# Five router groups of 5, 4, 2, 3 and 2 pairs in place of six in the second layer of a cross-attention and mixture-of-experts kernel

## The chip, the cores and the metric

One NeuronCore of a Trainium2 chip runs the kernel alone. The metric is the device time of one execution in microseconds (us). TensorE (PE in the profile; PEld are its weight loads) multiplies matrices, VectorE (DVE) and ScalarE (ACT) work elementwise, GpSimd (POOL) does small arithmetic and issues the indirect DMAs, SyncE (SP) issues plain DMAs. The engines run their own instruction streams in order and wait for each other by semaphores.

## The reference

Two layers over x (32 batches of 128 tokens, 128 features). Each adds gated cross-attention (16 heads of 8) to a context and then a gated mixture of 8 experts. The change touches the router of layer 2, in which each token goes to its two best experts:

```
x = x + tanh(g_xattn[1]) * xattn(layernorm(x), ctx, Wq, Wkv)
xt = layernorm(x).reshape(4096, 128)
probs = softmax(xt @ gate_w.T)                 # 8 experts
top_w, top_i = top_k(probs, 2)
top_w = top_w / (top_w.sum(-1) + 1e-9)
out_all = gelu(xt @ w1 + b1) @ w2 + b2         # hidden size 512
x = x + tanh(g_ffn[1]) * (out_all[top_i] * top_w).sum(1)
```

## The kernel before

The batches are worked on in 16 pairs. The attention of a layer is a software pipeline of slots, `pair_slots`: in slot p the pair p is in its middle, p + 4 is entering, and the pairs before are being finished. In each slot there are eight units; unit u begins with four score matmuls for maxima (L937), which VectorE reduces (`maxima`, L1397), and has one score matmul (L920), which ScalarE exponentiates (L730). All other work of a slot is placed between these units by hand, on each engine.

In layer 2 the router runs inside the attention. `GROUPS` gives (first pair, pairs) of its groups. When the last pair L of a group has its logits, in slot L + 4, VectorE takes the steps 0 to 11, 13 and 14 of `choose` (best and second-best expert of each token, a mask per batch, and the place of each token among its expert's rows) in the eight units as `STEPS` says. TensorE counts the masks in between (`rank_group`, n + 2 matmuls for n batches) and ScalarE takes one exponential (`shares`). In slot L + 5, unit 4, VectorE takes the six steps `WEIGHTS`, after which the rows can go out. The last two groups are routed after slot 16 in `drain`, between the first expert tiles. A step's instruction works on n x 8 columns, or on n.

GpSimd then sends each row twice (once per chosen expert) into the DRAM tensor `dispatched`: `dispatch` (L645) is one indirect DMA of 128 rows, two for each batch. The first `IN_SLOTS` groups are sent in the slots, in portions written out in `stores`. In a slot GpSimd sends one dispatch at its start, then does the small arithmetic of the statistics (`deviations`, L588 to L591, and L610, L611), and then sends up to six, gated by the score count:

```
for unit, (k, b) in zip(range(7 - len(gated), 7), gated):
    pool.wait_ge(s_banks, 8 * a.g - 4 + unit + 1)
    dispatch(k, b)
```

A group's first portion ("newer") goes last in its slot, behind a wait for the weights. In slot 16 two go first, then the deviations, then the rest. The last two groups go in one row each (`rest_of_stores`), 12 and 8 dispatches.

The experts' tiles take 256 rows of one expert. The first `EARLY` (11) tiles are filled from the groups up to `EARLY_GROUP`, 9 pairs in all; SP waits for the stores of these groups (`SCAT`) and for the table before it loads the first tile (L526). Per tile, TensorE transposes the rows (L899), multiplies into hidden (L1191) and back (L1213, which waits until VectorE has read the last result, L1824); GpSimd scatters the result (L690). Finished rows come back to the tokens in chunks, one per group (`CHUNKS`): SP loads both copies (L545, L546) some tiles later, VectorE adds them up and to x (`combine`, L1845, L1848), SP stores.

Of the kernel before, what the change touches and what calls it, by code (L numbers as in the profile page):

```python
# [44 lines left out]
LOW_BITS = BITS * (ROUNDS - HIGH)  # L45
GROUPS = ((0, 3), (3, 3), (6, 3), (9, 2), (11, 3), (14, 2))
NB = 6
NEEDED = len(GROUPS) + 1
EARLY_GROUP = 2
IN_SLOTS = 4  # L50
EARLY = -(-(sum(GROUPS[EARLY_GROUP]) * 4 * P - E * (TILE - 1)) // TILE)
# [131 lines left out]
def program(nc, at, x_in, ctx_in, gates_in, wsq_in, wg_in, vec_in, w0_in, w1_in, const_in,  # L183
# [9 lines left out]
    with ExitStack() as ctx:  # L193
# [123 lines left out]
        ST, MB, PF, PG, PA, PO = bank[0:2], bank[2:4], bank[4], bank[5], bank[6], bank[7]  # L317
        RANKS = (PO, PO, PO, PO, PA, PO)

# [242 lines left out]
        def _(pool):  # L562
# [85 lines left out]
            def stores(p):  # L648

                todo = []  # L650
                for k in range(IN_SLOTS):
                    d = Group(k)
                    turn = p - d.last - 5
                    if turn in (0, 1, 2):
                        ends = ((0, 2, 7, 12), (0, 2, 7, 12), (0, 2, 8, 12), (0, 4, 8, 8))[k]
                        todo += [(i % 2, d.b + i // 2) for i in range(ends[turn], ends[turn + 1])]
                return todo
# [22 lines left out]
            def second_experts():  # L680
                rest_of_stores(4, 0, 3)
                deviations(LAST)
                rest_of_stores(4, 3, 12)
                for i in range(TILES[1]):
                    a = Tile(1, i)
                    if i == 1:
                        rest_of_stores(5, 0, 8)
                    pool.wait_ge(y_scaled, i + 1)
                    for c in range(2):
                        pool.indirect_dma_start(ys[1][:, :], bass.IndirectOffsetOnAxis(ap=META_ROW[:, a.f, c:c + 1], axis=0),  # L690
                                                YS[:, a.f, c, :], None).then_inc(SC[a.f], 16)
# [8 lines left out]
        def _(act):  # L700
# [113 lines left out]
            def drain(i):  # L814

                if i == -2:
                    shares(Group(4))  # L820
                    keep_transposed(BEFORE_LAST)
                if i == 0:
                    keep_logits(BEFORE_LAST)
                if i == 1:
                    normalise(LAST)
                if i == 2:
                    keep_transposed(LAST)
                if i == 3:
                    keep_logits(LAST)
                if i == 4:  # L830
                    shares(Group(5))

# [56 lines left out]
        def _(pe):  # L889
# [225 lines left out]
            def drain(i):  # L1115
# [6 lines left out]
                if i == -1:  # L1122
                    pe.wait_ge(av_kept, 2 * PAIRS)
                    pe.wait_ge(g_mask, 5)
                    rank_group(Group(4))
                if i == 0:
# [5 lines left out]
                if i == 5:  # L1132
                    pe.wait_ge(g_mask, 6)
                    pe.wait_ge(o_kept, 2 * PAIRS)
                    rank_group(Group(5))
                    table_counts(1)
# [11 lines left out]
            def expert_layer(layer):  # L1148
# [26 lines left out]
                def slot(tile):  # L1175
# [19 lines left out]
                    if a := tile(-1):  # L1195
# [12 lines left out]
                        else:  # L1208
                            if a.i == 0:
                                pe.wait_ge(g_read, 5)  # L1210
                            for c in range(2):
# [14 lines left out]
        def _(dve):  # L1226
# [120 lines left out]
            WEIGHTS = (12, 15, 16, 17, 18, 19)  # L1347
# [141 lines left out]
            def drain(i):  # L1489
# [9 lines left out]
                if i == -2:  # L1499
                    steps(4, range(12))  # L1500
                if i == -1:
                    steps(4, (13, 14, *WEIGHTS))
                if i == 0:
# [3 lines left out]
                if i == 4:  # L1507
                    steps(5, range(12))
                if i == 5:
                    steps(5, (13, 14, *WEIGHTS))  # L1510
                if i == 6:
# [386 lines left out]
```

## Time and profile before

| | us |
|---|---|
| median of 3 runs | 743.63 (742.41 to 745.63) |
| profiled execution | 743.77 |
| its span in the profile | 742.1 |
| attention of layer 2, slots 4 to 13 | 402.33 to 510.42 |
| steady expert tiles of layer 2 | 608 to 717 |

The profile is of one execution on the chip. In a timeline, a row has the start and the duration in us, the engine and line, what is written from what, and in brackets how long the engine was idle before and what released it. In a table of stretches, each engine has its busy time and its count of instructions. The chain is the work that ended last, followed back from the last instruction. Matmuls are pipelined and the ends of them are modelled; idle time of an engine that is not the bottleneck costs nothing.

### The profile page before, as it was taken

The numbers are of one execution on the slowest core, as the hardware profiler recorded it, in microseconds if no ns is written. First come the engines' busy times: TensorE is split into PE (matmuls) and PEld (weight loads), VectorE is DVE, ScalarE is ACT, GpSimd is POOL, SyncE is SP. The second block draws the span as 40 slices with busy tenths as digits, with TensorE's granted clock in tenths as the row PEclk, the third lists the DMA queues.
The fourth block names the chain that finished last, engine by engine and source line by source line (L and its number), as shares of the span: only waits on it lengthen the run. The fifth ranks groups of instructions, "written<-read, shape, count | busy, mean of one in ns | idle before, by whom it ended". The sixth has DMA issues, their size and how long they took to land.

```text
span 742.1 us, 17427 instructions
## 1 busy us (share of the span) xinstructions
PE 566.1 (76%) x5765; PEld 461.6 (62%) x5765; DVE 489.9 (66%) x1575; ACT 378.8 (51%) x940; POOL 307.6 (41%) x431
## 2 busy tenths in 40 slices
PE   6789999998711058795679988986876749999991
PEld 4667777776510047685457766654655639999991
DVE  5889889986367944435879998977752523336442
ACT  2167777776532023331356765755544426666670
POOL 5512223311200056637642236555655554455553
PEclk8899999999955559999899999999777959999997
DMA  5344444441010013334454555331022112244523
GB/s 168 100 116 130 142 131 117 132 127 39 22 66 1 1 39 87 86 86 126 134 159 124 169 162 153 97 112 50 32 60 69 56 41 73 73 138 144 156 84 110
DMA packets 99864, 72.59 MB, mean 98 GB/s; under 512 B 13272, under 2 KB 93272, under 8 KB 99752
## 3 DMA queue, kind: packets, MB, share of 16 engines
q1 hardware_dynamic: 88496, 53.64, 25.0%
q0 software_dynamic: 6816, 14.10, 6.4%
q10 hardware_dynamic: 4464, 3.73, 1.8%
q8 instruction: 48, 0.79, 0.4%
q14 instruction: 40, 0.33, 0.1%
HBM read 42.14 MB, written 29.85 MB: 97 GB/s over the span
## 4 chain that ended last, share of the span: by engine, by line
PE 57%; issue 11%; DVE 11%; ACT 8%; POOL 4%; DMA 3%; another core or an unknown queue 3%; SPq 1%; POOLq 0%; ACTq 0%; DVEq 0%
PE bank L1191 11%; PE bank L1213 9%; PE bank L899 8%; PE bank L1059 7%; PE bank L920 6%; PE bank L937 6%; PE bank L1205 3%; DVE PT L1706 2%; ACT OT L783 2%; ACT PT L730 2%; POOL dispatched L645 2%; PE bank L1021 1%; PE bank L981 1%; DVE MX L1397 1%
## 5 line engine op out<-in xcount | busy, mean ns | idle before, releaser
L730 ACT ACTIVATE PT<-bank 128x512 f32<-128x512 f32 x256 | 152.2, 598 | 120.1 <-PE bank L920 105.3
L1397 DVE TENSOR_REDUCE MX<-bank 128x4 f32<-128x512 f32 x256 | 172.9, 681 | 34.9 <-PE bank L937 28.3
L937 PE MATMUL bank<-KS,QS_N 96*128 96x128 f16 x1024 | 103.5, 225 | 16.1 <-DVE MX L1397 8.3
L1191 PE MATMUL bank<-XGT,XT_HL_WR 128*128 128x256 f32 (+1 forms) x468 | 102.8, 358 | 7.4 <-ACT XGT L856 7.2
L690 POOL DMA_INDIRECT returned<-PT,META_ROW x78 | 77.3, 991 | 66.6 <-ACT PT L880 51.3
L937 PEld LDWEIGHTS bank<-KS,QS_N 96*128 96x128 f16 x1024 | 76.4, 102 | 40.8 <-issue 16.3
L920 PE MATMUL bank<-QS_N,KS 98*128 98x512 f16 x256 | 100.7, 398 | 0.9 <-ACT PT L730 0.4
L1213 PE MATMUL bank<-WALL,HT 128*128 x624 | 79.8, 283 | 23.2 <-DVE PT L1824 15.2
L1213 PEld LDWEIGHTS bank<-WALL,HT 128*128 128x128 f32 x624 | 78.6, 199 | 26.5 <-issue 24.5
L1191 PEld LDWEIGHTS bank<-XGT,XT_HL_WR 128*128 128x128 f32 x468 | 80.4, 200 | 16.4 <-ACT XGT L856 9.1
L645 POOL DMA_INDIRECT dispatched<-N,SLOT x64 | 63.4, 991 | 54.7 <-DVE N L1337 28.1
L1059 PE MATMUL bank<-PT,VA 128*32 128x128 f32 x2048 | 74.5, 290 | 4.2 <-ACT PT L730 4.2
L856 ACT ACTIVATE XGT<-bank 128x128 f32<-128x128 f32 (+1 forms) x78 | 25.8, 331 | 96.4 <-PE bank L899 77.6
L673 POOL DMA_INDIRECT PT<-normed,LIST x39 | 38.7, 991 | 78.4 <-DVE LIST L1774 59.1
L1059 PEld LDWEIGHTS bank<-PT,VA 128*32 128x32 f32 x2048 | 55.6, 115 | 24.1 <-issue 14.0
L1824 DVE TENSOR_TENSOR PT<-bank,WALL 128x256 f32<-128x256 f32 x39 | 16.6, 425 | 81.4 <-PE bank L1213 53.7
L1799 DVE COPY XT_HL_WR<-WALL 128x512 f32 (+1 forms) x78 | 35.5, 456 | 51.5 <-PE bank L1205 24.2
L869 ACT ACTIVATE HT<-bank,XT_HL_WR 128x256 f32<-128x256 f32 x156 | 61.4, 472 | 5.6 <-remote 3.8
L588 POOL TENSOR_SCALAR MINUS<-MV_N 128x2 f32<-128x2 f32 x32 | 7.6, 238 | 128.2 <-DVE MV_N L1269 127.6
L640 POOL DMA_INDIRECT HT<-returned,SLOT x32 | 31.6, 989 | 18.9 <-DMA returned<-PT 10.3
L899 PE MATMUL bank<-CONST,OT 128*128 128x128 f32 x128 | 22.5, 302 | 20.1 <-ACT OT L783 18.5
L899 PEld LDWEIGHTS bank<-CONST,OT 128*128 128x128 f32 x128 | 14.5, 148 | 29.9 <-ACT OT L783 28.0
(244 smaller groups left out, 1028.7 us busy)
## 6 DMA issues: line engine op xcount, KB each, us to landing
spread<-XT_HL_WR SPq DMA_DIRECT2D x96, 128.0 KB
QS_N<-spread SPq DMA_DIRECT2D x128, 48.0 KB
KS<-spread SPq DMA_DIRECT2D x32, 192.0 KB
PT<-dispatched SPq DMA_DIRECT2D x39, 132.0 KB
WALL<-in_w SPq DMA_DIRECT2D x8, 578.0 KB
CT<-in_ctx SPq DMA_DIRECT2D x32, 128.0 KB
returned<-PT SPq DMA_DIRECT2D x39, 64.0 KB
WALL<-in_w ACTq DMA_DIRECT2D x8, 256.0 KB, 2.8
```

The source lines that it names most:

```text
L645: pool.indirect_dma_start(xs[:, :], bass.IndirectOffsetOnAxis(ap=SLOT[:, k, b:b + 1], axis=0), N[:, b, :], None).then_inc(SCAT[d.k], 16)
L673: pool.indirect_dma_start(XG6[:, i % 6, 0:D], None, normed[:, :], bass.IndirectOffsetOnAxis(ap=LIST[:, i:i + 1], axis=0)).then_inc(XA[i % ...
L690: pool.indirect_dma_start(ys[1][:, :], bass.IndirectOffsetOnAxis(ap=META_ROW[:, a.f, c:c + 1], axis=0), YS[:, a.f, c, :], None).then_inc(S ...
L730: nc.scalar.activation(PT[:, c, 4 * g:4 * g + 4, :].rearrange("p j q -> p (j q)"), ST[i % 2][:, :], ACT.Exp, scale=SCALE[layer]).then_inc( ...
L869: last = nc.scalar.activation(HT[:, a.u, m, :], bank[2 * a.u + m // 2][:, TILE * (m % 2):TILE * (m % 2) + TILE], ACT.Gelu, bias=WR[:, a.t, ...
L899: return nc.tensor.transpose(to, of, ident[0:n, 0:n])
L920: nc.tensor.matmul(ST[i % 2][:, :].rearrange("p (j q) -> p j q", j=J), KS[0:98, x.r, g, c * P:(c + 1) * P], QS[0:98, x.r, J * g:J * g + J, ...
L937: last = nc.tensor.matmul(MB[i % 2][:, j * P:(j + 1) * P], QS[0:96, m.r, J * g + j, c * P:(c + 1) * P], KS[0:96, m.r, g, c * P:(c + 1) * P ...
L1059: last = nc.tensor.matmul(PA[32 * g:32 * g + 32, 256 * c + P * (j // 2):256 * c + P * (j // 2) + P], VA[:, b.r, c, head(g, j), :], PT[:, c ...
L1191: last = nc.tensor.matmul(bank[2 * a.u + m // 2][:, n * (m % 2):n * (m % 2) + n], WR[:, a.t, m * P:(m + 1) * P], XGT[:, a.u, 0:n], start=T ...
L1213: last = nc.tensor.matmul(PA[:, c * D:(c + 1) * D], HT[:, a.u, m, c * P:(c + 1) * P], WALL[:, bass.ds(r + (W1COLS[1] + m * D), D)], start= ...
L1397: V.tensor_reduce(out=MX[:, m.u, 2 * J * g + c:2 * J * (g + 1):2], in_=MB[i % 2][:, :].rearrange("p (j k) -> p j k", j=J), op=ALU.max, axi ...
```

## The change

Layer 2's router takes five groups of 5, 4, 2, 3 and 2 pairs. The pairs of the last three groups, and so their slots, are those of the last three before. The first nine pairs, which are the early list, were three groups and are two; their routing moves from slots 6, 9 and 12 to slots 8 and 12, their weights from slots 7, 10 and 13 to slots 9 and 13. Three groups in place of four are sent in the slots. Dispatches in slots 7 to 16 are now 0, 0, 2, 6, 6, 6, 3, 7, 8, 6; they were 2, 5, 5, 2, 5, 5, 2, 6, 8, 4. Buffers and a constant are widened to ten batches. Chunks of returned rows follow the groups: 10, 8, 4, 6 and 4 batches in place of 6, 6, 6, 4, 6 and 4. `EARLY` stays 11.

```diff
-GROUPS = ((0, 3), (3, 3), (6, 3), (9, 2), (11, 3), (14, 2))
-NB = 6
+GROUPS = ((0, 5), (5, 4), (9, 2), (11, 3), (14, 2))
+NB = 10
 NEEDED = len(GROUPS) + 1
-EARLY_GROUP = 2
-IN_SLOTS = 4
+EARLY_GROUP = 1
+IN_SLOTS = 3
...
-        RANKS = (PO, PO, PO, PO, PA, PO)
+        RANKS = (PO, PO, PO, PA, PO)
...
                     turn = p - d.last - 5
-                    if turn in (0, 1, 2):
-                        ends = ((0, 2, 7, 12), (0, 2, 7, 12), (0, 2, 8, 12), (0, 4, 8, 8))[k]
+                    if turn in (0, 1, 2, 3):
+                        ends = ((0, 2, 8, 14, 20), (0, 3, 10, 15, 16), (0, 3, 8, 8, 8))[k]
                         todo += [(i % 2, d.b + i // 2) for i in range(ends[turn], ends[turn + 1])]
...
-                rest_of_stores(4, 0, 3)
+                rest_of_stores(3, 0, 3)
                 deviations(LAST)
-                rest_of_stores(4, 3, 12)
+                rest_of_stores(3, 3, 12)
...
-                        rest_of_stores(5, 0, 8)
+                        rest_of_stores(4, 0, 8)
```

The other lines of the diff only renumber the last two groups (4 and 5 become 3 and 4) in the `drain` functions and waits.

## Rows read from the trace of the kernel before

**Rows 1.** Page, part 1: busy time, share of span, instructions.

```profile
PE 566.1 (76%) x5765; PEld 461.6 (62%) x5765; DVE 489.9 (66%) x1575; ACT 378.8 (51%) x940; POOL 307.6 (41%) x431
```

**Rows 2.** Busy times by stretch (PE, PEld, DVE, ACT, POOL; clock; DMA), expert stage.

```profile
608.00:717.00 109.00, 109.00 (x758) 102.69 (x758) 50.91 (x217) 72.57 (x203) 56.12 (x57) 0.99 0.36 108
```

**Rows 3.** Chain that ended last: start, us, what.

```profile
531.75 0.96 POOL dispatched L645
...
539.34 0.96 POOL dispatched L645
...
588.82 14.99 another core or an unknown queue
```

**Rows 4.** Busy times as in rows 2, layer 2's slots 4, 6 to 9, 11, 12.

```profile
402.33:411.81 9.48, 9.08 (x127) 6.83 (x126) 9.04 (x26) 7.12 (x16) 2.29 (x6) 1.00 0.46 143
...
421.28:432.70 11.42, 9.87 (x142) 7.49 (x140) 11.08 (x40) 7.70 (x18) 2.29 (x6) 1.00 0.58 161
432.70:442.75 10.05, 9.38 (x126) 6.75 (x125) 9.67 (x32) 7.32 (x17) 4.35 (x8) 1.00 0.49 146
442.75:454.33 11.58, 9.43 (x122) 6.97 (x120) 8.90 (x27) 6.49 (x15) 7.69 (x13) 0.93 0.69 205
454.33:466.52 12.19, 10.64 (x140) 8.07 (x139) 11.43 (x39) 7.50 (x18) 7.08 (x10) 0.93 0.39 118
...
476.57:487.91 11.34, 9.21 (x122) 6.74 (x120) 8.91 (x27) 6.49 (x15) 7.52 (x12) 0.95 0.39 115
487.91:500.30 12.39, 10.96 (x140) 8.13 (x138) 10.54 (x33) 7.49 (x18) 6.15 (x9) 0.91 0.32 93
```

**Rows 5.** GpSimd's timeline: start, us, instruction, [idle before <- releaser].

```profile
447.05 1.07 POOL L645 DMA_INDIRECT dispatched<-N,SLOT  x1 [0.19 <-issue]
...
449.69 0.96 POOL L645 DMA_INDIRECT dispatched<-N,SLOT  x1 [0.30 <-issue]
...
492.68 0.96 POOL L645 DMA_INDIRECT dispatched<-N,SLOT  x1 [2.06 <-PE bank L920]
...
512.37 1.09 POOL L645 DMA_INDIRECT dispatched<-N,SLOT  x1 [0.17 <-issue]
...
517.56 0.96 POOL L645 DMA_INDIRECT dispatched<-N,SLOT  x1 [0.30 <-issue]
...
528.56 1.09 POOL L645 DMA_INDIRECT dispatched<-N,SLOT  x1 [0.87 <-PE bank L920]
...
555.75 1.09 POOL L645 DMA_INDIRECT dispatched<-N,SLOT  x1 [0.17 <-issue]
...
568.52 0.96 POOL L690 DMA_INDIRECT returned<-PT,META_ROW  x1 [0.30 <-issue]
```

**Rows 6.** ScalarE's timeline: first scores after three rows of dispatches.

```profile
451.54 0.60 ACT L730 ACTIVATE PT<-bank 128x512 f32<-128x512 f32 x1 [2.07 <-PE bank L920]
...
520.27 0.60 ACT L730 ACTIVATE PT<-bank 128x512 f32<-128x512 f32 x1 [3.71 <-PE bank L920]
...
541.87 0.60 ACT L730 ACTIVATE PT<-bank 128x512 f32<-128x512 f32 x1 [5.54 <-remote]
```

**Rows 7.** VectorE's timeline: first and last of twelve steps, waits, sums.

```profile
542.67 0.20 DVE L1281 TENSOR_REDUCE TOP<-LG 128x6 f32<-128x48 f32 x1 [3.81 <-ACT LG L807]
...
545.53 0.25 DVE L1315 TENSOR_REDUCE MASKG<-MASKG 128x8 bf16<-128x56 bf16 x1
...
569.35 0.42 DVE L1824 TENSOR_TENSOR PT<-bank,WALL 128x256 f32<-128x256 f32 x1 [9.48 <-remote]
...
574.29 0.18 DVE L1281 TENSOR_REDUCE TOP<-LG 128x4 f32<-128x32 f32 x1
...
576.93 0.23 DVE L1315 TENSOR_REDUCE MASKG<-MASKG 128x8 bf16<-128x40 bf16 x1
...
676.82 1.94 DVE L1848 SCALAR_TENSOR_TENSOR X<-QS_N,GATES,X 128x768 f32<-128x768 f32 x2
```

**Rows 8.** SP's timeline: the first load of expert rows in layer 2.

```profile
542.91 0.40 SPq L526 DMA_DIRECT2D PT<-dispatched  x1
```

More of the change, by code:

```diff
@@ L819, in drain @@
                 if i == -2:
-                    shares(Group(4))
+                    shares(Group(3))
                     keep_transposed(BEFORE_LAST)
@@ L830, in drain @@
                 if i == 4:
-                    shares(Group(5))
+                    shares(Group(4))
             def values_of(a):
@@ L1123, in drain @@
                     pe.wait_ge(av_kept, 2 * PAIRS)
-                    pe.wait_ge(g_mask, 5)
-                    rank_group(Group(4))
+                    pe.wait_ge(g_mask, 4)
+                    rank_group(Group(3))
                 if i == 0:
@@ L1132, in drain @@
                 if i == 5:
-                    pe.wait_ge(g_mask, 6)
+                    pe.wait_ge(g_mask, 5)
                     pe.wait_ge(o_kept, 2 * PAIRS)
-                    rank_group(Group(5))
+                    rank_group(Group(4))
                     table_counts(1)
@@ L1209, in slot @@
                             if a.i == 0:
-                                pe.wait_ge(g_read, 5)
+                                pe.wait_ge(g_read, 4)
                             for c in range(2):
@@ L1499, in drain @@
                 if i == -2:
-                    steps(4, range(12))
+                    steps(3, range(12))
                 if i == -1:
-                    steps(4, (13, 14, *WEIGHTS))
+                    steps(3, (13, 14, *WEIGHTS))
                 if i == 0:
@@ L1507, in drain @@
                 if i == 4:
-                    steps(5, range(12))
+                    steps(4, range(12))
                 if i == 5:
-                    steps(5, (13, 14, *WEIGHTS))
+                    steps(4, (13, 14, *WEIGHTS))
                 if i == 6:
```

## The prediction

> **What bounds the kernel now.** First part 1 of the page: TensorE is busy for 76% of the span and VectorE for 66%, an average over stages with different limits [rows 1]. So I went on to the chain that ended last, stage by stage. In the experts of layer 2, between 608 and 717 us, TensorE is busy for the whole 109 us; whatever VectorE or SP do there is hidden as long as it stays in its gaps [rows 2]. Before that stage the chain runs through GpSimd: seven indirect stores from 531.75 to 540.30, one every 1.27 us, are on it, and for the 14.99 us up to 603.81 the chain finds nobody at work [rows 3]. In the attention of layer 2 the chain changes hands within every slot, so there I read the length of whole slots, from the first maximum of one (L1397) to that of the next.
>
> A plain slot, slot 4, takes 9.48 us [rows 4]. Slot 6, in which the first group is routed (steps 0 to 11, 13 and 14 on VectorE), takes 11.42: 1.94 more. Slot 7, with the weights of that group and its first two dispatches, takes 10.05: 0.57 more. Slots 8 and 11 route nothing, but GpSimd sends five dispatches in each, and they take 11.58 and 11.34: 2.10 and 1.86 more. Slots 9 and 12 route and dispatch five: 12.19 and 12.39, or 0.77 and 0.97 above slot 6 [rows 4]. So a dispatch costs some 0.4 us in a slot without routing and under 0.2 in one with it, and dispatches are the second cost of these slots beside routing.
>
> How they cost is seen in slot 8. Three dispatches go back to back from 447.05 to 450.65 [rows 5]; ScalarE has waited 2.07 us for a score from TensorE when it goes on at 451.54 [rows 6]. In slot 14 five go back to back from 512.37 to 518.52 and the same wait is 3.71 us; after the row up to 540.30 it is 5.54, and behind the eleven stores that go from 555.75 to 569.48 VectorE waits 9.48 us for TensorE [rows 5, 7]. While GpSimd sends indirect stores in an unbroken row, TensorE's signals come late, and the longer the row, the later. Two more in the row cost 3.71 - 2.07 = 1.64, or 0.82 each; eight more cost 9.48 - 2.07 = 7.41, or 0.93 each [rows 6, 7]. The step of a row itself, 1.27 us, is the upper bound, and nothing the lower one (the signals may be late for another reason than the row). I call this price x and take 0.82, from the row nearest in length.
>
> **The change part by part.**
>
> *One routing chain less.* Layer 2 routes 3, 3 and 3 pairs before; after, 5 and 4. The remaining groups keep their pairs and slots, as does the early list of nine pairs. The chain of slots 6 and 7 goes, 1.94 + 0.57 = 2.51 us, along with TensorE's eight rank matmuls and one exponential that lie inside those slots. The two that are left are wider. Twelve steps on four batches took from 574.29 to 577.16, on six from 542.67 to 545.78: 2.87 against 3.11, which is 0.01 us per step and batch [rows 7]. Four and two batches more, 20 steps: 6 x 20 x 0.01 = 1.20 if all of it is exposed, nothing if the maxima between hide it. I take all. Net: **-1.31** (ends -2.51 and -1.31). Ranking the wider groups takes 12 and 10 matmuls in place of three times 8; it lies in the same slots and goes with the 1.94.
>
> *Dispatches moved, none dropped.* There are 44 in the slots before and after. Slots 7 to 12 had 2, 5, 5, 2, 5, 5; now slots 9 to 12 have 2, 6, 6, 6. At the old five per slot, the excess for dispatches falls from 2.10 + 1.86 + 0.77 + 0.97 = 5.70 to twice 1.98 and once 0.97 = 4.93: **-0.77**. This is because two plain slots and one routing slot carry what two and two did. The sixth then comes on top. In slots 10 and 11 GpSimd has no gap: in slot 8 the first gated one starts 0.19 us after the instruction before it [rows 5], so the row goes from three to four: x each. In slot 12 GpSimd waited 2.06 us for a score before 492.68 [rows 5], room for one more: nothing (at worst x; I leave that in the range).
>
> *Slots 13 and 14.* Three in place of two and seven in place of six, again rows that get longer by one: x each.
>
> *Slots 15 and 16.* What GpSimd sends between the routing of slot 15 and the deviations of slot 16 is nine behind the leading one, before (3 gated, 4 new, 2) and after (4, 3, 2). But one moves ahead of the gate at 531.75, into 0.87 us of waiting before 528.56 [rows 5], so the row of seven that ends at 540.30 [rows 3] gets six. It costs 1.27 less, of which 1.27 - 0.87 = 0.40 may come back: **-0.87** (ends -1.27 and 0). TensorE goes on when that row is over: ScalarE's wait ends at 541.87 [rows 6]. After the deviations come four dispatches in place of two. On GpSimd itself they fall into its wait for the weights of the next-to-last group; but TensorE's last values, transposes and rank fall in there, and by the same reading the row holds them: 2 x. All that follows, the last two groups' stores above all, starts from that rank.
>
> *The last early dispatch.* Of these nine it was the third and becomes the eighth, behind three of the next group, and SP waits for it before it loads the first expert rows. The eighth was issued one step before 539.34, at 538.07, and the load went out at 542.91, over 4 us later [rows 3, 8], so I put nothing.
>
> *Returned rows.* Chunks of ten and eight batches stand for six, six and six; the last three are as before, and so is the tail. VectorE combined the first two chunks back to back, two instructions on 768 elements in 1.94 us at 676.82, and TensorE stayed busy [rows 2, 7]. One on 1280 would take at most 0.97 x 10 / 6 = 1.62. Nothing; uncovered, the chunk of eight would cost at most 2 x 0.97 x 2 / 6 = 0.65 more than one of six. The two loads and one store saved, and 32 columns more of constants, are hidden too.
>
> **The sum.** -1.31 - 0.77 - 0.87 = -2.95, plus six places where a row gets longer (10, 11, 13, 14, twice in 16): -2.95 + 6x. With x = 0.82 it is **+1.97 us**. The profiled execution took 743.77 us (span 742.1), 0.14 above the median, so I start from 743.77: **745.7 us**. A difference under about 0.5%, 3.7 us, can't be told from no change here.
>
> **A rule weighed against the row.** The row is slot 14 against slot 8: two more in the row, 1.64 us more waiting [rows 5, 6]. The Trainium skill, page "DMA: Bandwidth & Descriptors", section "Anatomy of one DMA", says that a DMA issued by GpSimd has a fixed cost that is nearly all completion latency, and that one "can emit a lot of descriptors before the incremental cost shows up". By that, lengthening a row is free and the time would be the first rival's, 740.8; by the row, at 0.82 us each, it is 745.7, and I go by the row.
>
> **The rivals.**
>
> *Rows are free (x = 0).* TensorE is late once per slot with dispatches whatever their number, say because something of its own falls there. For it: slots 8 and 11, with the same five, differ by 0.24 us, and a slot pays about 2 us for any row. Against it: 2.07 and 3.71 for three and five. Time: 743.77 - 2.95 = 740.8; if the wider steps are hidden as well, -2.51 - 0.77 - 0.87 = -4.15, 739.6. The Trainium skill's rule above would give this.
>
> *Every further dispatch holds TensorE for its whole step (x = 1.27).* The place is the unbroken rows of slots 10, 11, 13, 14 and 16. For it: in the row of eleven nothing moves on TensorE's side until it ends. Against it: 0.82 and 0.93. Time: -2.95 + 7.62 = +4.67, 748.4. It decides (slower by over 3.7) from x = (3.7 + 2.95) / 6 = 1.11 on.
>
> *The routing was not on the path.* Then slots 6 and 7 stay at 11.42 and 10.05 without the chain, and -1.31 becomes +1.20: with x = 0.82 the sum is +4.48, 748.3. Against it: slot 4, with the same maxima and no routing, took 9.48.
>
> *The late early dispatch starts the expert rows late.* Only if TensorE is released over 2 us sooner than now; each further step would cost 1.27. Worth 1 to 2 us, 746 to 748.
>
> **How the numbers follow.** Forecast (x from 0.4 to 1.1, 743.2 to 747.4): 0.52. Rows free: 0.21. Full price: 0.19. Routing off the path: 0.04. Late early dispatch: 0.04. The low end, 740.8, is the free case's own time, which leaves about half of it out; the high end, 748.5, takes in the full price. Faster by over 3.7 us needs the free case with the wider steps hidden: 0.09, and 0.06 for fewer waits than I count in the shorter late row, 0.15. Slower: most of the full price and of the fourth and fifth cases, and a little of the forecast, 0.25. No change: 0.60.
>
> **What the changed profile would show.** Slots 6 and 7 at about 9.5 us; slot 8 at 11.4 to 12.3; slots 10 and 11 at 11.5 + x; ScalarE's wait in slot 14 at 3.71 + x; six in the row that ends before the deviations of slot 16; the first store of the next-to-last group moved by the sum. Wrong if slot 10 or 11 is no longer than slot 8 was, if the wait in slot 14 does not grow, or if the rank after the last four dispatches is not late by about 2 x.

## The result and the profile after

The changed kernel takes 748.3 us (median of 29 executions, 741.07 to 754.68), the kernel before, beside it, 743.87 us (29 executions). The ratio is 1.0058, with a 95% interval of 1.0036 to 1.0079: 4.3 us slower, from 2.7 to 5.9. The sign of the forecast (745.7 us, or 1.97 slower) was right and its range held the time, 0.2 us inside the upper end; the size was short by 2.3 us of the difference. What was measured is nearest to the rival in which every further dispatch costs its whole step (748.4). Against the bound of 0.5% (3.7 us) it lies just on the slower side, which had a chance of 0.25 against 0.60 for no change, with an interval that reaches over the bound.

The profiled execution took 740.9 us (span 739.0), among the shortest of its kernel, so its total says nothing. A second profiled execution of the same kernel took 749.44 us; a second one of the kernel before took 748.08, 4.3 more than the first, and of that 4.2 lie ahead of slot 6, where nothing was changed, and 0.1 behind. So I compare stages, from slot 6 on, and use two executions of each kernel where I can.

First the page of the changed kernel, part 1, as in [rows 1]: TensorE's busy time is the same, VectorE's 2.9 us less.

```profile
PE 565.5 (77%) x5763; PEld 459.6 (62%) x5763; DVE 487.0 (66%) x1553; ACT 378.6 (51%) x939; POOL 306.2 (41%) x431
```

Then its slots 6 to 13 (start and end of the slot, its length, busy times, the granted clock behind POOL, DMA share, GB/s), which answer to [rows 4].

```profile
417.91:427.38 9.47, 9.07 (x127) 6.82 (x126) 9.03 (x25) 7.12 (x16) 2.29 (x6) 1.00 0.64 182
427.38:436.85 9.47, 9.08 (x127) 6.83 (x126) 9.03 (x26) 7.12 (x16) 2.29 (x6) 1.00 0.57 165
436.85:448.87 12.02, 10.12 (x146) 7.63 (x144) 11.68 (x40) 7.79 (x18) 2.32 (x7) 1.00 0.56 157
448.87:458.99 10.12, 9.16 (x125) 6.71 (x125) 9.74 (x31) 7.26 (x17) 4.32 (x8) 1.00 0.45 139
458.99:471.93 12.94, 9.43 (x122) 6.97 (x120) 8.91 (x27) 6.49 (x15) 8.64 (x14) 0.91 0.37 106
471.93:485.05 13.12, 11.59 (x128) 8.49 (x127) 9.21 (x24) 7.09 (x16) 8.00 (x11) 0.83 0.37 103
485.05:497.46 12.41, 9.73 (x141) 7.40 (x139) 10.49 (x34) 7.68 (x18) 7.27 (x10) 1.00 0.36 99
497.46:507.66 10.20, 8.18 (x128) 5.99 (x131) 8.25 (x24) 6.09 (x15) 4.51 (x8) 1.00 0.21 61
```

Slots 6 and 7 are now plain ones, 9.47 us each. Slots 8 and 9, with the first group of five pairs, take 12.02 and 10.12. Slots 10 and 11, with six dispatches each, take 12.94 and 13.12. The second execution repeats all of this but slot 13; its slots 10, 11 and 13:

```profile
464.39:477.35 12.96, 9.44 (x122) 6.95 (x120) 8.92 (x27) 6.49 (x15) 8.62 (x14) 0.91 0.37 106
477.35:490.56 13.21, 11.62 (x128) 8.49 (x127) 9.23 (x24) 7.09 (x16) 7.97 (x11) 0.83 0.37 103
...
503.08:515.17 12.09, 9.48 (x125) 6.75 (x123) 8.26 (x24) 6.74 (x15) 4.38 (x7) 0.89 0.17 52
```

GpSimd's timeline of the changed kernel (start, us, instruction, idle time before it and what ended it) shows four gated dispatches in a row in slot 10, six in the row ahead of the deviations of slot 16, four behind them, and the first stores of the last two groups, as in [rows 5].

```profile
463.30 1.07 POOL L645 DMA_INDIRECT dispatched<-N,SLOT  x1 [0.19 <-issue]
...
467.20 0.96 POOL L645 DMA_INDIRECT dispatched<-N,SLOT  x1 [0.30 <-issue]
...
530.33 0.96 POOL L645 DMA_INDIRECT dispatched<-N,SLOT  x1 [0.99 <-remote]
...
536.65 0.96 POOL L645 DMA_INDIRECT dispatched<-N,SLOT  x1 [0.30 <-issue]
...
539.92 1.10 POOL L645 DMA_INDIRECT dispatched<-N,SLOT  x1 [0.17 <-issue]
...
543.86 0.96 POOL L645 DMA_INDIRECT dispatched<-N,SLOT  x1 [0.30 <-issue]
550.32 0.96 POOL L645 DMA_INDIRECT dispatched<-N,SLOT  x1 [5.50 <-DVE N L1337]
...
579.18 0.96 POOL L645 DMA_INDIRECT dispatched<-N,SLOT  x1 [9.45 <-DVE N L1337]
```

ScalarE's timeline shows the waits behind those rows, as in [rows 6]: behind the four of slot 10, the six of slot 14, the six ahead of the deviations and the four behind them.

```profile
469.14 0.60 ACT L730 ACTIVATE PT<-bank 128x512 f32<-128x512 f32 x1 [3.42 <-remote]
...
518.13 0.60 ACT L730 ACTIVATE PT<-bank 128x512 f32<-128x512 f32 x1 [4.29 <-remote]
...
539.09 0.60 ACT L730 ACTIVATE PT<-bank 128x512 f32<-128x512 f32 x1 [3.61 <-PE bank L920]
...
545.66 0.60 ACT L783 ACTIVATE OT<-bank 128x512 f32<-128x512 f32 x1 [5.41 <-remote]
```

SP's first load of expert rows, as in [rows 8], and the expert stage, as in [rows 2], in which TensorE is busy throughout as before:

```profile
540.11 2.90 SPq L526 DMA_DIRECT2D PT<-dispatched  x3
```

```profile
605.00:715.00 110.00, 110.00 (x768) 103.97 (x768) 51.81 (x222) 72.60 (x204) 56.98 (x59) 1.00 0.36 108
```

The same by stage; before is [rows 4], [rows 8] and the trace, and the column of the prediction holds its terms put into their stages. "Store" is the first store of the next-to-last group (550.34 in the kernel before), "last store" that of the last group (581.23).

| stage, us | before | predicted change | change, first execution | change, second |
|---|---|---|---|---|
| slots 6 and 7 | 21.47 | -2.51 | -2.53 | -2.53 |
| slots 8 and 9 | 23.78 | -1.51 | -1.64 | -1.63 |
| slots 10 and 11 | 21.39 | +3.17 | +4.67 | +4.78 |
| slot 12 | 12.39 | +0.40 | +0.02 | +0.13 |
| slot 13 | 10.12 | +0.82 | +0.08 | +1.97 |
| slot 14 to the first expert load | 32.49 | -0.05 | -0.04 | +0.48 |
| first expert load to store | 7.43 | +1.64 | +2.78 | +2.31 |
| store to last store | 30.89 | 0 | -2.03 | -0.48 |
| last store to the end | 160.69 | 0 | -0.88 | -1.41 |
| from slot 6 to the end | 320.65 | +1.96 | +0.43 | +3.62 |

(The predicted entries: slots 8 and 9 are the old 6 and 7 with four batches more, 21.47 + 0.80 - 23.78; slots 10 and 11 are twice 9.48 + 1.98 + 0.82, less 21.39; slot 14 to the load is 0.82 - 0.87.) The sum was short in slots 10 and 11, in one execution in slot 13, and behind the late row; part of it came back in the last two stages, which the prediction had at nothing. From slot 6 on the two executions show +0.43 and +3.62, both less than the 4.3 us between the many executions of the two kernels: the stages place the larger losses and gains, but two executions don't add up to the whole.

### The profile page after: what moved, and what is told of

Same layout as the page of the kernel before. It is cut to its first block, busy times and chain, and to the rows that moved or that the text cites. A ratio compares the mean times of both kernels' runs of the same rounds, so it can differ in the third digit from the quotient of the medians.

```text
span 739.0 us, 17381 instructions
## 1 busy us (share of the span) xinstructions
PE 565.5 (77%) x5763; PEld 459.6 (62%) x5763; DVE 487.0 (66%) x1553; ACT 378.6 (51%) x939; POOL 306.2 (41%) x431
## 4 chain that ended last, share of the span: by engine, by line
PE 51%; DVE 14%; issue 10%; ACT 10%; another core or an unknown queue 6%; DMA 4%; POOL 2%; SPq 2%; POOLq 0%; DVEq 0%; ACTq 0%
PE bank L1191 11%; PE bank L1213 8%; PE bank L899 8%; PE bank L1059 5%; PE bank L920 5%; PE bank L937 5%; PE bank L1205 3%; DVE MX L1397 2%; ACT OT L783 2%; ACT PT L730 2%; DVE PT L1706 2%; PE bank L1021 1%; ACT XT_HL_WR L763 1%; DVE XN L1436 1%
## 5 line engine op out<-in xcount | busy, mean ns | idle before, releaser
L920 PE MATMUL bank<-QS_N,KS 98*128 98x512 f16 x256 | 100.2, 395 | 1.3 <-DMA QS_N<-MH 0.9
```

Source lines behind the costliest of these rows:

```text
L920: nc.tensor.matmul(ST[i % 2][:, :].rearrange("p (j q) -> p j q", j=J), KS[0:98, x.r, g, c * P:(c + 1) * P], QS[0:98, x.r, J * g:J * g + J, ...
```

## The experiments

The runs were on several chips; the kernel before, beside them, had medians of 743.1, 750.5, 743.4 (one execution) and 751.5 us, in the order of the four groups of runs. So totals are compared as ratios to it, and places by their stage in the profile.

### The two kernels again

No edit.

> The kernel before, unchanged, profiled a second time, to tell what repeats from one execution to the next. Row theory (each dispatch added to an unbroken row on GpSimd holds TensorE's signals longer): slots 8 and 11 within 0.3 us of 11.6 and 11.3, slot 14's ScalarE wait within 0.3 of 3.7, since these are set by the order of the work. Chance theory (the measured loss comes from stages that the change does not touch): the same slots differ by 1 us or more from the first profile, and the loss cannot be placed.

Measured: 743.23 us, ratio 0.9981 (0.9944 to 1.0018). Slots 8 and 11 repeated: 11.34 and 11.04 us. ScalarE's wait in slot 14 did not: it was 2.30 us, not 3.71, and a second one behind it was 2.40. There a gate held GpSimd for 0.69 us behind the first of the five dispatches, so that the unbroken row had four. The stage from slot 14 to the first expert load took 32.54 us all the same (32.49). So the wait on which x was built is not set by the order of the work alone, and 1.4 us less of it gave no time back.

> The changed kernel, profiled a second time. Row theory: slots 6 and 7 at 9.5 us, slots 10 and 11 at 12.9 to 13.1 as in its first profile (11.6 and 11.3 for five dispatches), slot 14's wait near 4.5, and the next-to-last group's first store again about 2.5 to 3 us further behind the first expert load than in the kernel before (10.2 against 7.4). Chance theory: slots 10 and 11 fall back to about 11.5 and the gap between first load and first store differs from 10.2 by over 1 us.

Measured: 747.34 us, ratio 1.0048 (1.0021 to 1.0076). The loss is there again, and this execution's stages are the table's last column. Slot 13 took 10.20 in one execution of the changed kernel and 12.09 in the other; in the five later runs whose slots 12 and 13 send the same dispatches it took 11.5 to 12.9 us. So it is usually some 2 us longer than before, not 0.1. That this is the price of its third dispatch is not shown: in the run with six in the kernel before, slot 13 sends two as ever and took 11.70.

### Five in place of six

```diff
-if turn in (0, 1, 2, 3):
-    ends = ((0, 2, 8, 14, 20), (0, 3, 10, 15, 16), (0, 3, 8, 8, 8))[k]
+if turn in (0, 1, 2, 3, 4):
+    ends = ((0, 2, 7, 12, 18, 20), (0, 3, 10, 15, 16, 16), (0, 3, 8, 8, 8, 8))[k]
```

> The changed kernel with five dispatches in slots 10 and 11 in place of six; the two left over go in slot 13 (five there in place of three). Slots 12 and 14 to 16 unchanged. Row theory: slots 10 and 11 at 11.3 to 11.7 in place of 13, slot 13 longer by 0.5 to 1.5; in sum 1 to 2.5 us faster than the changed kernel. Theory that a row costs the same whatever its length: slots 10 and 11 stay at 13, or were 13 by chance; in sum no gain.

Measured: 749.63 us, ratio 1.0067 (1.0038 to 1.0096): not faster than the changed kernel. Its slots 10, 11, 12 and 13:

```profile
463.76:475.32 11.56, 9.42 (x122) 6.97 (x120) 8.91 (x26) 6.49 (x15) 7.67 (x13) 0.92 0.39 113
475.32:486.97 11.65, 10.02 (x128) 7.46 (x127) 9.21 (x25) 7.09 (x16) 7.05 (x10) 0.94 0.39 111
486.97:499.93 12.96, 11.48 (x141) 8.50 (x139) 10.39 (x35) 7.57 (x18) 7.29 (x10) 0.87 0.34 95
499.93:508.70 8.77, 7.30 (x115) 5.55 (x115) 8.14 (x24) 5.95 (x14) 4.05 (x7) 1.00 0.24 64
```

Slots 10 and 11 fell from 12.95 and 13.2 to 11.56 and 11.65, the lengths of the old slots with five. So a sixth dispatch makes each of them 1.4 to 1.6 us longer, and without it a plain slot has the price that the prediction gave to five (9.48 + 1.98 = 11.46). The time was lost again later: from the start of slot 14 to the first expert load it took 35.5 us in place of 32.5 to 33.0, and from store to last store 32.8 in place of 28.9 to 30.4. The expectation held for slots 10 and 11; slot 13, with two more dispatches, got shorter (8.77) and not longer, and the total did not fall. Whether the two that moved cost the later time is not shown.

### Two late dispatches in place of four

```diff
-ends = ((0, 2, 8, 14, 20), (0, 3, 10, 15, 16), (0, 3, 8, 8, 8))[k]
+ends = ((0, 2, 8, 14, 20), (0, 5, 12, 16, 16), (0, 4, 8, 8, 8))[k]
```

> The changed kernel with slots 15 and 16 as in the kernel before (8 and 4 dispatches, two after the deviations in place of four); the two moved ones go in slot 13 (five in place of three). Late-row theory (the four dispatches of slot 16 delay TensorE's last values and the rank, and with them the stores of the last two groups): the next-to-last group's first store comes 7.4 us after the first expert load in place of 10.2, slot 13 is 0.5 to 1.5 longer, and the sum is 1.5 to 3 us faster than the changed kernel. Rival (a delay there is given back before the steady tiles, since GpSimd's row sets when TensorE goes on): the store comes earlier, but the steady tiles start no earlier, and the sum is within 1 us of the changed kernel.

Measured: 744.7 us, ratio 1.0028 (0.9998 to 1.0057). From the first expert load to the store it took 7.06 us, as in the kernel before (7.43), against 10.2 and 9.7 with four late dispatches. So the late row of four costs 2.3 to 2.8 us at its place, 1.2 to 1.4 for each further dispatch, where 0.82 was put. Slot 13, which now sends five, took 13.80, and part of the gain went there. The total is lower than the changed kernel's, but the two intervals overlap, so a gain in the whole isn't shown.

### Six in the kernel before

```diff
-ends = ((0, 2, 7, 12), (0, 2, 7, 12), (0, 2, 8, 12), (0, 4, 8, 8))[k]
+ends = ((0, 2, 8, 12), (0, 2, 8, 12), (0, 2, 8, 12), (0, 2, 8, 8))[k]
```

> The kernel before with its six groups of three pairs, and nothing changed but where the early dispatches stand: slots 8 and 11 send six in place of five, slots 9 and 12 four in place of five, slot 15 sends six, and slot 16 sends four before and after its routing as in the changed kernel. Row theory (a longer row holds TensorE): slots 8 and 11 go from 11.6 and 11.3 to about 13 us, slots 9 and 12 gain at most 1 us each, the first store of the next-to-last group comes some 2.5 us later after the first expert load (9.7 to 10.2 us in place of 7.4), and the whole is 2 to 5 us slower than before. Rival (the length of slots 10 and 11 of the changed kernel belongs to the regrouping, such as the wider rank or where a wait falls): slots 8 and 11 stay at 11.3 to 11.6 and the whole stays within 1 us of before. Slots 6 and 7 together stay at 21.5 us by both.

Measured: 757.22 us, ratio 1.0102 (1.0049 to 1.0155). Its slots 8, 9, 11 and 12:

```profile
446.44:459.49 13.05, 9.43 (x122) 6.97 (x120) 8.91 (x26) 6.50 (x15) 8.64 (x14) 0.86 0.63 194
459.49:472.44 12.95, 11.48 (x140) 8.64 (x139) 11.34 (x38) 7.49 (x18) 6.12 (x9) 0.87 0.33 96
...
482.49:495.47 12.98, 9.43 (x122) 6.98 (x120) 8.91 (x26) 6.83 (x16) 8.65 (x14) 0.92 0.36 105
495.47:507.56 12.09, 10.61 (x138) 7.97 (x137) 10.24 (x33) 7.49 (x18) 5.07 (x7) 0.92 0.31 90
```

With six groups and nothing regrouped, a plain slot with six dispatches takes 13.05 and 12.98 us, 1.47 and 1.64 more than with five [rows 4]. The store comes 10.9 us after the first expert load in place of 7.4, with four late dispatches as in the changed kernel. Taking one dispatch out of the routing slots 9 and 12 gives nothing back in the one (12.95 against 12.19) and 0.3 in the other (12.09 against 12.39). So the prices come with where the dispatches stand, six in a plain slot and four in the late row, and don't need the wider groups. The kernel was slower by more than was expected.

### Pauses between the dispatches

```diff
 for unit, (k, b) in zip(range(7 - len(gated), 7), gated):
     pool.wait_ge(s_banks, 8 * a.g - 4 + unit + 1)
+    if p in (10, 11, 14) and unit > 7 - len(gated):
+        chain.link(nc.gpsimd.tensor_tensor(out=PAUSE[:, :], in0=const("ones")[:, 0:2], in1=EXPO[:, :], op=ALU.pow))
     dispatch(k, b)
```

> The changed kernel, with an operation of about 0.7 us on GpSimd (a power of two columns, written to a tile that nobody reads) ahead of each gated dispatch of slots 10, 11 and 14. The number of dispatches stays, the rows are broken. Unbroken-row theory: slots 10 and 11 come down from 13 us by 1 us or more and ScalarE's long wait in slot 14 gets shorter. Number theory (each dispatch costs TensorE its part wherever it stands): slots 10 and 11 stay within 0.3 us of 13. Order theory (what matters is when the last dispatch of the slot is sent): they get longer, by up to 0.7 us for each pause, 3 us in all, and so does the whole.

Measured: 759.76 us, ratio 1.0121 (1.0058 to 1.0184); slots 10, 11 and 12 took 9.03, 15.86 and 15.23, 40.12 together against 38.47 in the changed kernel. The step between dispatches rose from 1.27 to 2.1 us, the pauses filling it. ScalarE's and VectorE's timelines at the end of the broken row of slot 10 and behind it:

```profile
481.69 0.60 ACT L733 ACTIVATE PT<-bank 128x512 f32<-128x512 f32 x1 [1.26 <-PE bank L923]
485.07 0.88 ACT L799 ACTIVATE N<-X,OFFSET_N,RSTD_N 128x128 f32<-128x128 f32 x2 [2.78 <-POOL OFFSET_N L592]
```

```profile
487.40 0.60 DVE L1439 TENSOR_SCALAR XN<-X,MV,RSTD 128x128 f32<-128x128 f32 x2 [3.73 <-POOL RSTD L612]
```

In the broken row of slot 10 the wait of 3.42 us for a score is gone; the longest is 1.26. But now the engines wait for GpSimd itself, which comes to the next deviations only behind its last dispatch. The wait behind an unbroken row can be broken up; the time isn't won, as GpSimd's queue has no room for the pauses. The order theory was nearest, by the sum of the slots and by the whole.

### The last two groups' stores among the scatters

```diff
-rest_of_stores(4, 3, 12)
+rest_of_stores(4, 3, 5)
 ...
-    if i == 1:
-        rest_of_stores(5, 0, 8)
 ...     # behind the two scatters of tile i
+    if i < 4:
+        rest_of_stores(4, 5 + 2 * i, min(7 + 2 * i, 12))
+    elif i < 8:
+        rest_of_stores(5, 2 * (i - 4), 2 * (i - 3))
```

The same for the changed kernel, with groups 3 and 4.

> The kernel before, with the stores of the last two groups no longer in rows of nine after the deviations and eight after the first tile, but two at a time among the scatters of the expert tiles of layer 2: five of the next-to-last group before the first tile, two after each of the first four tiles, two of the last group after each of the next four. The order of groups and the number of stores stay. Row theory (TensorE is held while a long row goes on): the first store of the last group no longer ends a stretch of 30.9 us in which TensorE waits 9 and 15 us; the expert tiles start while stores are still to come, and the whole is 5 to 15 us faster. Rival (TensorE is held by the number of indirect transfers still to be sent, or the last group's table is the bound): the tiles wait all the same, and the whole is within 2 us of before or slower.

> The changed kernel with the same regrouping of the last two groups' stores among the scatters of the expert tiles of layer 2 as in the run before. Row theory: faster than the changed kernel by as much as the run before is faster than its base, 5 to 15 us; the difference of the two kernels (3 to 5 us in favour of the kernel before) stays or shrinks, since the late row of four in slot 16 then delays less. Rival: within 2 us of the changed kernel or slower.

Measured: 749.66 us, ratio 1.0022 (0.9984 to 1.0060), and 754.51 us, ratio 1.0051 (1.0020 to 1.0083); the change costs about as much as ever, 4.9 us between the two medians. 5 to 15 us faster was a clear miss. VectorE's timeline of the first of the two (results of the expert tiles):

```profile
562.41 0.42 DVE L1826 TENSOR_TENSOR PT<-bank,WALL 128x256 f32<-128x256 f32 x1 [1.27 <-issue]
572.79 0.42 DVE L1826 TENSOR_TENSOR PT<-bank,WALL 128x256 f32<-128x256 f32 x1 [8.39 <-remote]
...
606.02 0.42 DVE L1826 TENSOR_TENSOR PT<-bank,WALL 128x256 f32<-128x256 f32 x1 [5.51 <-remote]
616.82 0.22 DVE L1808 SCALAR_TENSOR_TENSOR PICK<-PT,STARTF,CONST 128x2 f32<-128x2 f32 x1 [4.87 <-DMA PT<-dispatched]
```

The second tile's result comes at 562.41, 7 us earlier than in [rows 7] (569.35), but then VectorE waits as long as it did behind the row of eleven (8.39 against 9.48), and at the end for rows that are stored late: the last store is issued at 611.48 in place of 590.08. GpSimd sends scatters and stores back to back all the same. So the price there doesn't need eleven stores in one row; what stayed the same is how many indirect transfers GpSimd has to send.

### A ladder of extra stores in empty slots

```diff
+EXTRA = {4: (0, 5, 6), 5: (0, 4, 5, 6), 6: (0, 3, 4, 5, 6), 7: (0, 2, 3, 4, 5, 6)}   # gates by slot; the first has none
 ...     # the first at the slot's start, the others behind their gates
+pool.indirect_dma_start(practice[i][:, :], bass.IndirectOffsetOnAxis(ap=LIST[:, 0:1], axis=0),
+                        CONST[:, 0:ROW], None).then_inc(scat5, 16)
```

> The changed kernel with eighteen indirect stores added that nobody reads: the same 128 rows of 528 bytes as a dispatch, from a constant tile to a scratch tensor, three in slot 4, four in slot 5, five in slot 6 and six in slot 7, where the changed kernel sends nothing and a slot takes 9.47 us. They stand as the kernel's own do: one ahead of the normalisation, the others behind the gates of the last units up to unit 6. Theory (a longer row costs more with each further dispatch): 3 and 4 cost up to 1 us, then 1 to 1.7 us for each further one, so about 10, 10.5, 11.6 and 13 us, the lengths of the real slots with as many. Rival (what lengthens slots 10 and 11 is their place, such as the ranks and the transfers behind real rows): all four slots stay within 1 us of 9.5. Rival (a fixed price for any row, as by the case of free rows in the prediction): all four grow alike.

Measured, timed once: 759.19 us beside 743.42 for the kernel before. Its slots 4 to 7, with three, four, five and six extra stores:

```profile
405.35:415.90 10.55, 9.19 (x128) 6.94 (x127) 9.10 (x25) 7.09 (x16) 5.43 (x9) 1.00 0.49 148
415.90:426.58 10.68, 9.08 (x127) 6.83 (x126) 8.96 (x27) 7.09 (x16) 6.40 (x10) 1.00 0.68 186
426.58:437.58 11.00, 9.21 (x127) 6.85 (x126) 8.96 (x26) 7.09 (x16) 7.35 (x11) 1.00 0.64 194
437.58:450.17 12.59, 10.70 (x127) 7.80 (x126) 9.18 (x27) 7.09 (x16) 8.31 (x12) 0.87 0.49 140
```

Three cost 1.08 us over the 9.47 of an empty slot; the slot with four is 0.13 longer than that, with five 0.32 more, with six 1.59 more. But the last step isn't the price of the sixth by itself: 1.49 of the 1.59 us are busy time of TensorE, 10.70 against 9.21 us for the same 127 matmuls, at a lower granted clock. The clock is low at the start of the slot with six, behind 1.56 us in which TensorE stood idle at the end of the slot with five:

```profile
437.58:440.50 2.92, 2.92 (x40) 2.13 (x38) 2.37 (x10) 1.47 (x3) 2.35 (x5) 0.50 0.27 105
```

That is ahead of the slot's gated stores, the first of which goes at 441.88. So a slot's stores are paid in part in the slot behind it, and as each number stands in one slot only, behind the next smaller one, the ladder can't tell the sixth's price from what the five before it left. What an empty slot leaves to GpSimd is in the waits of slot 7 of the changed kernel (engine, line, what ended the wait: us, times, longest):

```profile
POOL MINUS L588 <- DVE MV_N L1269: 6.0, 1, 6.0
...
POOL VE L610 <- DVE MV L1269: 0.8, 1, 0.8
```

6.8 us: five steps of 1.27 (6.35) fit into it, six (7.6) do not.

### The same ladder with the gates spread

```diff
-EXTRA = {4: (0, 5, 6), 5: (0, 4, 5, 6), 6: (0, 3, 4, 5, 6), 7: (0, 2, 3, 4, 5, 6)}
+EXTRA = {4: (0, 3, 6), 5: (0, 2, 4, 6), 6: (0, 1, 3, 5, 7), 7: (0, 1, 2, 4, 5, 7)}
```

> The same eighteen stores in the same slots, but their gates are spread over the eight units (3, 6; 2, 4, 6; 1, 3, 5, 7; 1, 2, 4, 5, 7 behind the first), so that GpSimd waits between them and, other than with the pauses, does nothing that could hold its own queue. Unbroken-row theory: slots 4 to 6 fall to within 0.5 us of 9.5, slot 7 to under 11.5. Number theory: the four slots are as long as with the gates at the last units, within 0.3 us.

Measured, timed once: 752.9 us. Its slots 4 to 7:

```profile
399.73:409.94 10.21, 9.08 (x127) 6.82 (x126) 9.15 (x25) 7.12 (x16) 5.45 (x9) 1.00 0.46 141
409.94:420.37 10.43, 9.20 (x127) 6.73 (x126) 9.14 (x25) 7.12 (x16) 6.40 (x10) 1.00 0.60 174
420.37:431.36 10.99, 9.37 (x128) 6.99 (x127) 9.11 (x25) 7.09 (x16) 7.36 (x11) 1.00 0.74 205
431.36:444.32 12.96, 9.76 (x125) 7.31 (x124) 9.05 (x26) 7.09 (x16) 8.63 (x14) 0.92 0.61 188
```

Three and four get 0.34 and 0.25 us cheaper when they stand apart, five and six don't (0.0, and 0.4 dearer; slot 8 behind them took 13.40 in place of 11.98, at a granted clock of 0.82): with so many, GpSimd is behind its gates and sends three or four in a row again. The number theory is nearer than the row theory. The two totals differ by 6 us where the sums of the four slots differ by 0.2 (44.82 and 44.59); that lies in other stages, and one execution of each can't tell more.

### The same bytes from another queue

```diff
+for k in range(EXTRA.get(p, 0)):          # 3, 4, 5 and 6 in slots 4 to 7, on SP
+    sp.dma_start(practice[...][0:P, :], CONST[:, 0:ROW]).then_inc(scat5, 16)
```

> The changed kernel with the same eighteen extra blocks of 128 rows of 528 bytes, three in slot 4, four in slot 5, five in slot 6, six in slot 7, but sent by SP as plain stores to consecutive rows of the scratch tensor, behind its own transfers of the slot; GpSimd sends nothing. If the bytes and packets are what holds TensorE, slots 4 to 7 grow as with the indirect stores (10.6, 10.7, 11.0 and 12.6 us). If it is GpSimd's sending, its place in GpSimd's queue and its way of addressing, they stay within 0.3 us of 9.47.

Measured, timed once: 762.97 us beside a median of 751.54. Slots 4 to 7 took 9.05, 10.76, 11.92 and 12.96, 44.7 together as with GpSimd's stores (44.8), with GpSimd waiting 8.5 us in slot 7. SP sends each slot's extra stores at its end, from 414.16 on, so three, four and five of them stand ahead in slots 5, 6 and 7, and none in slot 4. But the waits of slot 7 have another name:

```profile
POOL MINUS L594 <- DVE MV_N L1276: 8.5, 1, 8.5
...
PE bank L927 <- DMA QS_N<-MH: 2.0, 1, 2.0
```

TensorE waits for the maxima rows (QS_N<-MH), which SP sends behind the extra stores, at 0.43 to 0.50 us each. In the first ladder that wait isn't there, and TensorE's idle time is put down to "issue", nothing that the profile shows. So this run doesn't tell whether the bytes matter: in SP's queue the extra stores cost time by holding up what stands behind them. It shows again what a stall leaves behind: slot 7 has a granted clock of 0.87 and 10.60 us of TensorE's busy time here too, with no store from GpSimd at all.

### Evened out

```diff
-ends = ((0, 2, 8, 14, 20), (0, 3, 10, 15, 16), (0, 3, 8, 8, 8))[k]
+ends = ((0, 4, 9, 14, 20), (0, 4, 11, 16, 16), (0, 4, 8, 8, 8))[k]
```

> The two groups of five and four pairs as in the changed kernel, and no plain slot with more than five dispatches: slot 9 sends four in place of two, slots 10 and 11 five in place of six, slot 13 four in place of three, slot 14 seven as in the changed kernel, slot 15 nine in place of eight, slot 16 two on either side of its routing, as in the kernel before. Theory (the sixth dispatch of a plain slot is the dear one, and so is the late row of four): slots 10 and 11 fall from 13 to 11.6 us each, the gap ahead of the next-to-last group's stores from 10 to 7 us, slots 9 and 13 grow by 0.5 to 1.5 us each: 3 to 5 us faster than the changed kernel, 742 to 745 us, a ratio to the kernel before of 0.998 to 1.002. Rival (the price follows the dispatches to wherever they stand, as in the run with five per slot): within 2 us of the changed kernel, a ratio of 1.003 to 1.007.

Measured: 752.92 us beside 751.54, ratio 0.9988 (0.9959 to 1.0018). The median is 1.4 us above the other and the ratio below 1, both within the scatter: the loss of the change no longer shows, and a gain over the kernel before isn't shown. The changed kernel itself was not timed on this chip. Its slots 9, 10, 11 and 13:

```profile
457.94:468.07 10.13, 9.17 (x125) 6.71 (x125) 9.75 (x32) 7.25 (x17) 4.71 (x9) 1.00 0.46 139
468.07:481.35 13.28, 9.78 (x122) 7.04 (x120) 9.06 (x26) 6.49 (x15) 9.21 (x15) 0.93 0.36 108
481.35:493.10 11.75, 10.07 (x128) 7.46 (x127) 9.21 (x25) 7.09 (x16) 7.01 (x10) 0.93 0.40 110
...
506.28:518.15 11.87, 8.48 (x123) 6.14 (x120) 8.32 (x25) 6.28 (x15) 5.51 (x9) 0.95 0.20 59
```

Slot 11 has the price of five. Slot 10 has not: the four of slot 9 go out at its very end and the first of slot 10 right behind them, so slot 10 carries part of both. From the first expert load to the store it took 7.45 us, as expected. The profiled execution (753.34 us) shows these two gains, 1.1 and 2.3 us against the second execution of the changed kernel, and loses 2.5 us behind the last store and some in slots 12 and 14, so from slot 6 on this execution is no shorter than that one (324.5 against 324.3 us), and where in the stages the 4 to 5 us between the ratios were won is not settled.

## Why the prediction was right in sign and short in size

*What bounds the slots.* Right: the slots with six dispatches got longer, those without routing went to 9.47.

*One routing chain less, -2.51.* Right: -2.53, twice. The first wider group costs 22.14 - 21.47 = 0.67 of the 0.80 that were its share; in slot 12, with two batches more in each step and a sixth dispatch, nothing shows (12.41 and 12.52 against 12.39).

*Dispatches at five per slot, -0.77.* Right as a price: a plain slot with five takes 11.56 and 11.65 where 11.46 was put.

*x = 0.82 for each place where a row gets longer.* This is the step that failed. "Two more in the row cost 3.71 - 2.07 = 1.64, or 0.82 each" took the mean of two steps between three and five, read from one wait, as the price of the sixth. That wait doesn't repeat: it was 2.30 in the second execution of the kernel before. Slots 10 and 11 are 1.4 to 1.6 us longer with six than with five, late in slot 16 each further dispatch costs 1.2 to 1.4, and slot 13 is mostly 2 us longer for a reason that isn't shown. In slot 10 the price is waiting, and in slot 11 it is TensorE's busy time at a lower clock behind that wait, for which the sum had no term. In slot 14 ScalarE's wait was 4.29 in one execution and 4.85 in the other, 4.53 on the forecast; against 3.71 that is as put, against 2.30 it is not.

*Slots 15 and 16.* The row of six gave back more than was put: ScalarE's wait behind it fell from 5.54 to 3.61 (4.15 in the second execution), -1.9 and -1.4 for -0.87. The row of four cost more: the wait behind it rose from 2.57 in the kernel before to 5.41 (4.94), +2.8 and +2.4 for +1.64.

```profile
545.60 0.60 ACT L783 ACTIVATE OT<-bank 128x512 f32<-128x512 f32 x1 [2.57 <-PE bank L1059]
```

Against each other they were well put (+0.9 and +1.0 for +0.77); the store came later than that.

*The last early dispatch, the returned chunks, nothing each.* Right: the first load stands 32.45 and 32.97 us behind the start of slot 14 (32.49 and 32.54 before), and TensorE is busy for 110.00 of 110.00 us in the expert stage.

*What was missed: part comes back.* GpSimd waited 11.74 us for the weights of the last group in the kernel before, 9.45 and 11.02 after; the late row of four lies ahead of that wait and may eat into it. The stages behind the late store gave back 2.9 and 1.9 us in the two executions. So it is in part luck that the time fell inside the range: terms that were put too small met a gain that wasn't foreseen.

*The rivals.* Free rows: its time, 740.8, is excluded; in the ladder the slots with four and five are little longer than that with three (0.13 and 0.32), but in the real slots the sixth costs 1.4 to 1.6. The Trainium skill (page "DMA: Bandwidth & Descriptors", section "Anatomy of one DMA") says of descriptors that a lot of them can be emitted before an incremental cost shows; carried over to whole stores, as the prediction did, this goes with the fourth and fifth store of the ladder and not with the sixth dispatch of the real slots. Full price, 748.4: the total is its own, and slots 10 and 16 are near it with 1.4 and 1.2 to 1.4 for each further dispatch, but six equal prices of 1.27 don't make the sum, as some was given back. Routing off the path and the late expert rows did not happen.

Why the sixth costs its step and more is not settled. That it no longer fits into the 6.8 us which a slot leaves to GpSimd was argued from rows; it agrees with the pauses, which fill the queue further and make slots 10 to 12 longer in sum, and with the spread gates, which don't help at six. But in slots 10 and 11 of the changed kernel no engine is seen to wait for GpSimd; TensorE stands idle with no named reason, or for scores that ScalarE got late, and what holds it is open. In slot 10 TensorE's last matmul ahead of the stall (L920) starts at 466.81 and takes 0.38 us, yet VectorE, ScalarE and GpSimd all go on only at 469.11 to 469.39, about 1 us behind the last store of the row (467.20 to 468.16). TensorE is then idle for 3.1 us with six dispatches in the slot, and for 1.7 with five (in the run with five, and in slot 8 before): 1.4 us for one step of 1.27.

One rival was not tested. Each of these slots has one packet of 16 KB in the profile's instruction queue (q8), and in slot 10 and in slot 8 before it ends within 0.2 us of where TensorE falls idle (467.04 and 467.19; 450.90 and 450.95). Slots 6 and 7 of the changed kernel have such a packet too and no stall, so at most it matters beside the stores.

## What to carry to other kernels

Merging stages saves their fixed chains, and it also moves what hangs on them into fewer slots: count, for each engine's queue, how many steps fit into the time that it waits in an empty slot, and price the one that doesn't fit at a whole step at least (here 1.4 us for a step of 1.27), and the slot behind it too. A price between two points of a trace is no price beyond the larger of them, and a wait read once may not repeat; where the change goes one further, add dummies to an empty stage, one number at a time with empty slots behind it, and read busy time and clock beside the length. And put the work that the merging makes late where the queue has room, slot by slot, before judging the merge.

## What the runs showed of the hardware

The granted clock is a part of the price. In slot 10 of the changed kernel TensorE waits 3.1 us at one place. Behind that, from 470.30 to 476.00, the granted clock is 0.50 (1.2 GHz), and over slot 11 it is 0.83, a mean over the levels 2.4 and 1.2 GHz. TensorE's busy time there is 11.59 us; with five dispatches per slot it is 10.02 at 0.94. Those 1.57 us are as much as the 1.47 by which slot 11 differs. In slot 10 itself the busy times are equal (9.43 and 9.42) and the whole difference is waiting. TensorE's waits in these two slots of the changed kernel:

```profile
PE bank L899 <- ACT OT L783: 4.0, 2, 3.1
```

A shorter stall was enough in the ladder: behind 1.56 us of idle TensorE the clock was 0.50 too, from 437.58 to 440.50. And three indirect stores in a slot where nothing waits for them made it 1.08 us longer, or 0.74 when they stand apart, though GpSimd had 6.8 us to spare.
